# Three of the first chunk's residual steps on GpSimd instead of VectorE, with a new order of the work around them

### What is the reference?

```python
def block(x, ...):                                     # x: (4, 1024, 256), fp32
    xn = layernorm(x)                                  # no weight or bias
    return x + attn(xn) + tree(xn)

def attn(x):                                           # x is the xn of above
    x_res = x
    xn = layer_norm(x, ln_sc_w, ln_sc_b)
    y = silu(xn @ fc_w + fc_b)
    s = sconv(xn)                                      # layer_norm(h.real, ln_in_w, ln_in_b)
    x = s * y + x_res                                  # the residual that the change acts on
    ff = silu(layer_norm(x, ln_ffn_w, ln_ffn_b) @ fc1_w + fc1_b) @ fc2_w + fc2_b
    return x + ff

def sconv(x):                                          # running sums over the 1024 positions
    ln_phazor = (x @ phz_w + phz_b) * scale * 1j - 0.001
    row = exp(running sum of ln_phazor, first position left out)
    h = row * cumulative_sum(x / row) + exp(running sum of ln_phazor) * (lci_re + 1j * lci_im)
    return layer_norm(h.real, ln_in_w, ln_in_b)

def tree(x):                                           # 8 levels, 255 routers, 256 leaves
    gate = sigmoid((x @ Wq.T) @ routers.T)
    leaf_prob = product of gate or 1 - gate along each root-to-leaf path
    return (leaf_prob @ leaf_values) @ Wout_w.T + Wout_b
```

### Which lines change?

For the first chunk, y times shift, y times weight and the addition of x*q move to GpSimd, each as two instructions of 128 x 512. The scaling of x by q, which was part of the second of these on VectorE, becomes four ScalarE instructions (`weighted_residual(0)`). The lists of calls of GpSimd, ScalarE, VectorE and TensorE are put in a new order over the first three chunks; among other things TensorE's `fold_leaves` now stands behind `h_transpose(0, 0)` instead of ahead of `gate_product(0)`. The later parts of the lists are left out below; they are permutations of the same calls.

```diff
--- before.py
+++ after.py
@@ -330,6 +330,30 @@
                     pool.wait_ge(xn2_ready, 2 * c + 2)
                     pool.dma_start(x1[c % 2], x_chunks[c], accum_op=ALU.add).then_inc(x_added[c % 2], 16)
 
+            def over_half(row):
+                return row[:, :].unsqueeze(1).broadcast_to([P, T // 2, D])
+
+            def y_times_shift():
+                pool.wait_ge(y_ready, 2)
+                pool.wait_ge(rows_loaded, 32)
+                pool.wait_ge(gates_folded, 1)
+                for j in range(2):
+                    part = half(j, T)
+                    g.tensor_tensor(y_shift[:, part, :], y_tok[:, part, :], over_half(inner_b_row), ALU.mult).then_inc(y_shifted, 1)
+
+            def y_times_weight():
+                pool.wait_ge(y_shifted, 2)
+                for j in range(2):
+                    part = half(j, T)
+                    g.tensor_tensor(y_tok[:, part, :], y_tok[:, part, :], over_half(inner_w_row), ALU.mult).then_inc(y_weighted, 1)
+
+            def start_residual():
+                pool.wait_ge(y_shifted, 2)
+                pool.wait_ge(xq_ready, 1)
+                for j in range(2):
+                    part = half(j, T)
+                    g.tensor_tensor(x1[0][:, part, :], x1[0][:, part, :], y_shift[:, part, :], ALU.add).then_inc(x1_started, 1)
+
             def tree_top(c):
                 if has(c):
                     pool.wait_ge(tanh_ready, c + 1)
@@ -350,17 +374,20 @@
             norm0_scale(0)
             norm0_ratio(0)
             norm0_scale(1)
+            y_times_shift()
+            y_times_weight()
             norm0_ratio(1)
             tree_top(0)
             norm_h_scale(0)
+            start_residual()
+            norm0_scale(2)
             norm_1_scale(0)
-            norm0_scale(2)
             tree_top(1)
             norm_h_scale(1)
+            norm0_ratio(2)
+            norm_1_scale(1)
             add_x(0)
-            norm0_ratio(2)
             norm0_scale(3)
-            norm_1_scale(1)
             tree_top(2)
             norm_h_scale(2)
             for s in range(4, N + 3):
@@ -440,6 +467,8 @@
                 if has(c):
                     act.wait_ge(ln0_q, 2 * c + 2)
                     wait(act, out_done, 2 * (c - 1))
+                    if c == 0:
+                        act.wait_ge(leaves_folded, 1)
                     if c == 1:
                         act.wait_ge(hid_bias_mm, 1)
                         act.wait_ge(fc1_low, 1)
@@ -553,92 +582,93 @@
                 a.activation(leaf_h[:, :, :], leaf_ps, ACT.Copy, scale=1.0 / LEAVES).then_inc(leaf_w_high, 1)
 
             vector_columns()
-            phase_weight_high()
             normalise0(0, 0)
             normalise0(0, 1)
+            phase_weight_high()
             x_high(0, 0)
+            x_high(0, 1)
             y_weight_high()
-            x_high(0, 1)
             x_affine(0, 0)
             x_affine(0, 1)
+            copy_routers()
             hidden_weight_high()
             round_turns(0, 0)
+            absolute(0, 0)
+            gate_weight_high()
+            sine(0, 0)
             round_turns(0, 1)
-            copy_routers()
-            absolute(0, 0)
+            silu_y(0, 0)
             cosine(0, 0)
-            silu_y(0, 0)
-            sine(0, 0)
+            silu_y(0, 1)
+            normalise0(1)
+            absolute(0, 1)
+            cosine(0, 1)
+            sine(0, 1)
             copy_leaves()
-            absolute(0, 1)
-            gate_weight_high()
-            cosine(0, 1)
-            silu_y(0, 1)
-            sine(0, 1)
-            normalise0(1)
             gates(0)
             x_high(1, 0)
-            output_weight_high()
             x_high(1, 1)
             x_affine(1, 0)
+            x_affine(1, 1)
             leaf_weight_high()
-            x_affine(1, 1)
+            output_weight_high()
...
@@ -861,34 +891,15 @@
             def over_tokens(row):
                 return row[:, :].unsqueeze(1).broadcast_to([P, T, D])
 
-            def y_times_shift(c):
-                dve.wait_ge(y_ready, 2 * c + 2)
-                dve.wait_ge(rows_loaded, 32)
-                dve.wait_ge(gates_folded, 1)
-                v.tensor_tensor(y_shift, y_tok, over_tokens(inner_b_row), ALU.mult).then_inc(y_shifted, 1)
-
-            def start_residual(c):
-                dve.wait_ge(y_shifted, 1)
-                dve.wait_ge(ln0_q, 2 * c + 2)
-                dve.wait_ge(leaves_folded, 1)
-                for t in range(T):
-                    ins = v.scalar_tensor_tensor(out=x1[c][:, t, :], in0=xn_t[c][:, t, :], scalar=q_t[c][:, t:t + 1],
-                                                 in1=y_shift[:, t, :], op0=ALU.mult, op1=ALU.add)
-                ins.then_inc(x1_started, 1)
-
-            def y_times_weight(c):
-                dve.wait_ge(y_shifted, 1)
-                v.tensor_tensor(y_tok, y_tok, over_tokens(inner_w_row), ALU.mult).then_inc(y_weighted, 1)
-
             def inner_times_y(c, k):
-                dve.wait_ge(y_weighted, 1)
+                dve.wait_ge(y_weighted, 2)
                 dve.wait_ge(hn_ready, done(c, k))
                 part = half(k, T)
                 v.tensor_tensor(hn[:, part, :], hn[:, part, :], y_tok[:, part, :], ALU.mult).then_inc(z_ready, both(k))
 
             def finish_residual(c, k):
                 dve.wait_ge(z_ready, done(c, k))
-                dve.wait_ge(x1_started, 1)
+                dve.wait_ge(x1_started, 2)
                 part = half(k, T)
                 v.tensor_tensor(x1[c][:, part, :], x1[c][:, part, :], hn[:, part, :], ALU.add).then_inc(x1_ready, both(k))
 
@@ -911,7 +922,7 @@
             def first_residual(c):
                 if has(c):
                     dve.wait_ge(z_ready, 2 * c + 2)
-                    dve.wait_ge(xq_ready, c)
+                    dve.wait_ge(xq_ready, c + 1)
                     v.tensor_tensor(x1[c % 2], x1[c % 2], hn, ALU.add).then_inc(x1_ready, 2)
 
             def output(c):
@@ -998,111 +1009,108 @@
             x_parts(0)
             scale_phase_weight()
             negated_im()
+            x_sums(1)
             phase_weight_low()
-            x_sums(1)
-            x_parts(1)
             x_low(0, 0)
             x_low(0, 1)
             y_weight_low()
             head_biases()
+            x_parts(1)
             turn_sum(0, 0)
             turn_sum(0, 1)
             fraction(0, 0)
             hidden_weight_low()
+            times_sine(0, 0)
             fraction(0, 1)
+            gate_weight_low()
             times_cosine(0, 0)
-            times_sine(0, 0)
+            sine_sum(0, 0)
             cosine_sum(0, 0)
-            gate_weight_low()
-            sine_sum(0, 0)
-            y_times_shift(0)
+            turned_sine(0, 0)
+            turned_cosine(0, 0)
             times_cosine(0, 1)
-            turned_sine(0, 0)
-            y_times_weight(0)
+            add_parts(0, 0)
             times_sine(0, 1)
-            turned_cosine(0, 0)
+            cosine_sum(0, 1)
             sine_sum(0, 1)
-            cosine_sum(0, 1)
+            turned_cosine(0, 1)
+            turned_sine(0, 1)
             x_low(1, 0)
-            turned_cosine(0, 1)
-            add_parts(0, 0)
-            turned_sine(0, 1)
+            add_parts(0, 1)
             x_low(1, 1)
-            add_parts(0, 1)
-            start_residual(0)
+            x_sums(2)
             h_row_sums(0)
+            x_parts(2)
             turn_sum(1, 0)
+            hidden_biases()
             h_row_parts(0)
-            output_weight_low(0)
             turn_sum(1, 1)
             tree_bottom(0)
             inner_times_y(0, 0)
             fraction(1)
+            inner_times_y(0, 1)
             finish_residual(0, 0)
-            hidden_biases()
-            inner_times_y(0, 1)
+            output_weight_low(0)
+            finish_residual(0, 1)
             x1_row_sums(0, 0)
-            finish_residual(0, 1)
+            times_sine(1)
+            x1_row_sums(0, 1)
+            output_weight_low(1)
+            x1_row_parts(0)
...
@@ -1337,63 +1345,63 @@
                     ins = t_.matmul(leaf_ps[:, b, :], ones[0:2, :], bias_in, start=False, stop=True)
                 ins.then_inc(leaves_folded, 1)
 
+            spread_scale()
             transpose_vectors()
-            spread_scale()
             x_transpose(0, 0)
             x_transpose(0, 1)
+            routers_transpose()
             bias_of_head()
             phase_product(0, 0)
-            routers_transpose()
             phase_product(0, 1)
+            fold_gates()
             y_product(0, 0)
-            y_product(0, 1)
             pe.wait_ge(routers_copied, 1)
             leaves_transpose()
-            fold_gates()
-            fold_leaves()
+            y_product(0, 1)
             gate_product(0)
+            bias_of_hidden()
             x_transpose(1)
-            bias_of_hidden()
             pe.wait_ge(leaves_copied, 1)
             h_transpose(0, 0)
```

(150 more changed lines are left out.)

### Where does the old version spend its time?

One profiled execution on the slowest core, in us unless ns is written; L12 is line 12 of the kernel. 1 busy time (PEld: TensorE's weight loads), 2 busy tenths in 40 slices (PEclk: granted clock), 3 DMA queues, 4 the chain that ended last, 5 costly groups with the idle time before them and its releaser, 6 DMA issues.

```text
span 351.1 us, 6041 instructions
## 1 busy us (share of the span) xinstructions
PE 328.3 (93%) x2191; PEld 296.7 (84%) x2191; DVE 302.8 (86%) x560; ACT 236.7 (67%) x405; POOL 141.5 (40%) x201
## 2 busy tenths in 40 slices
PE   1898965999999999999999999999999999999996
PEld 0686855879898999889998999899989998999995
DVE  4789999999999998999989998999899969973412
ACT  2686548657985879577966887668867684855421
POOL 3401722495328444651496056625364226320000
PEclk9999696999999999999999999999999999999999
DMA  6931000103010501050103200050005000603101
GB/s 217 297 118 60 0 3 0 60 3 61 0 62 0 122 0 63 0 121 0 62 1 82 40 2 0 21 101 2 1 1 121 2 0 0 121 0 63 62 0 60
DMA packets 15812, 16.91 MB, mean 48 GB/s; under 512 B 581, under 2 KB 15463, under 8 KB 15783
## 3 DMA queue, kind: packets, MB, share of 16 engines
q1 hardware_dynamic: 11408, 12.06, 10.5%
q0 software_dynamic: 4320, 4.46, 8.3%
q10 hardware_dynamic: 55, 0.02, 0.0%
HBM read 12.34 MB, written 4.19 MB: 47 GB/s over the span
## 4 chain that ended last, share of the span: by engine, by line
PE 66%; DVE 6%; issue 2%; ACT 1%; DVEq 0%; ACTq 0%
PE out_ps L1152 28%; PE hid_ps L1152 20%; PE slot_b L1152 12%; PE slot_a L1159 3%; PE slot_a L1165 1%; PE slot_b L1159 1%; DVE hl L752 1%; DVE ss L794 1%; DVE cx L830 1%; PE slot_b L1196 1%; DVE sc L794 1%; DVE cx L843 0%; DVE x_sums L697 0%; DVE late L928 0%; ACT hh L508 0%
## 5 line engine op out<-in xcount | busy, mean ns | idle before, releaser
L503 ACT ACTIVATE late<-hid_ps,hid_b 128x512 f32<-128x512 f32 x64 | 43.8, 685 | 53.7 <-PE hid_ps L1152 38.1
L1152 PE MATMUL out_ps<-fc_h,hh 128*128 128x256 f32 x256 | 72.7, 284 | 0.4 <-DVE hl L752 0.2
L1152 PE MATMUL out_ps<-fc_l,hh 128*128 128x256 f32 x256 | 72.0, 281 | 0.0
L1152 PE MATMUL out_ps<-fc_h,hl 128*128 128x256 f32 x256 | 71.7, 280 | 0.0
L752 DVE TENSOR_TENSOR hl<-late,hh 128x512 fp32r<-128x512 f32 x64 | 43.9, 688 | 16.2 <-ACT hh L508 16.1
L1152 PE MATMUL hid_ps<-x2h,fc_h 128*128 128x512 f32 x128 | 52.1, 407 | 0.3 <-DVE x2l L752 0.3
L1152 PEld LDWEIGHTS out_ps<-fc_h,hh 128*128 128x128 f32 x256 | 48.1, 188 | 3.4 <-DVE hl L752 1.7
L1152 PE MATMUL hid_ps<-x2h,fc_l 128*128 128x512 f32 x128 | 50.5, 394 | 0.0
L1152 PE MATMUL hid_ps<-x2l,fc_h 128*128 128x512 f32 x128 | 50.4, 394 | 0.0
L1152 PEld LDWEIGHTS out_ps<-fc_l,hh 128*128 128x128 f32 x256 | 48.2, 188 | 1.4
L1152 PEld LDWEIGHTS out_ps<-fc_h,hl 128*128 128x128 f32 x256 | 48.3, 189 | 0.0
(11 more groups left out here) (169 smaller groups left out, 971.7 us busy)
## 6 DMA issues: line engine op xcount, KB each, us to landing
x_t<-in_L_attn_x_dram SPq DMA_DIRECT2D x8, 512.0 KB, 3.3
late<-in_L_attn_x_dram POOLq DMA_DIRECT2D x8, 512.0 KB, 6.7
out_dram<-late SPq DMA_DIRECT2D x7, 512.0 KB, 3.1
late<-in_L_attn_fc_w_dram SPq DMA_DIRECT2D x2, 1024.0 KB, 10.7
out_dram<-late SPq DMA_DIRECT2D x2, 256.0 KB, 2.2
late<-in_L_attn_phz_w_dram SPq DMA_DIRECT2D x1, 256.0 KB, 4.5
late<-in_L_attn_fc_w_dram SPq DMA_DIRECT2D x1, 256.0 KB, 6.4
late<-in_L_ffn_Wq_dram SPq DMA_DIRECT2D x1, 256.0 KB, 12.1
```

What stands on the lines that cost most here:

```text
L503: a.activation(hid[m % 2], hid_ps[:, m % 2, :], ACT.Silu, bias=hid_b[:, m:m + 1]).then_inc(hid_ready, 1)
L1152: ins = t_.matmul(dst, w, m, start=start and i == 0, stop=stop and i == len(terms) - 1, skip_group_check=True)
```

### How fast was the old version?

| | before |
|---|---|
| median of 3 runs | 352.87 us (352.74 to 355.04) |
| profiled execution, own time | 353.24 us |
| its span in the trace | 351.1 us |
| TensorE matmul busy | 328.3 us (93%) |
| VectorE busy | 302.8 us (86%) |
| ScalarE busy | 236.7 us (67%) |
| GpSimd busy | 141.5 us (40%) |

### What did the forecast say?

The prediction took VectorE to bound where the change acts, with TensorE dense from 110 us on. It summed 352.9 - 4.0 + 2.0 = 350.9 us, 8 times in 10 between 347.5 and 355.0.

### Did it help?

Change in run time: +1.5%.

| | before | after |
|---|---|---|
| median | 353.96 us (4 runs, 352.74 to 355.11) | 359.44 us (4 runs, 357.61 to 360.16) |
| after / before | | 1.0154, 95% interval 1.0112 to 1.0197 |
| profiled execution, own time | 353.24 us | 357.61 us |
| its span | 351.1 us | 355.8 us |
| TensorE matmul busy | 328.3 us | 329.7 us |

What follows compares the result with a forecast made beforehand.

Steps and rivals of the forecast that it cites:

- The bound: Where the change acts, VectorE binds, busy 5.00 us of 5.00 from 50 to 55 us; TensorE dense from 110 us.
- What the move takes away: Three first-chunk steps off VectorE, 1.20, 1.22 and 1.77 us, ahead of the first feed-forward product: about 4.0 us saved with overlap.
- The charge for GpSimd in VectorE's way: On VectorE, waits on GpSimd or on its late results: about 2 us added.
- the 1.15 us that it was estimated to take on GpSimd: One half of 512 on GpSimd, by the slope of smaller products, 1.9 ns an element; some 7 us for six.
- this shut-out: Each GpSimd half shuts VectorE out for its whole length: 7 us of waits against 4 us, about 356 us; no separate chance.
- the GpSimd instruction that it cited: Evidence that GpSimd and VectorE obstruct each other: 128x4 took 4.13 us on GpSimd while VectorE ran tile operations.
- The new order: Reordered calls move work VectorE must do anyway; the tree is freed earlier, counted as nothing since VectorE binds.
- the fold of the leaves: Moved behind the gate product, it frees the tree earlier; counted as nothing.

### Why was the prediction wrong?

The forecast was 350.9 us, a gain of 2 us, between 347.5 and 355.0. The kernel went from 353.96 to 359.44 us (ratio 1.0154, interval 1.0112 to 1.0197). There are two causes, and each was shown by undoing it and by doing it alone: GpSimd's six halves held VectorE up for 6.2 us, more than the 4.1 us of work taken off it, and a transposition moved ahead on TensorE started VectorE's dense stretch 3.2 us late.

**The bound was named rightly.** The prediction held that VectorE binds where the change acts: after the change it is busy 4.97 us of 5.00 from 50 to 55 us, TensorE 3.34. TensorE is dense from 110 us on (242.31 of 246.00 us busy). So what VectorE loses early is mostly seen at the end.

**What the move takes away was sized rightly, 4.0 us.** With the three steps given back to VectorE they took 1.20, 1.22 and 1.65 us there.

**The charge for GpSimd in VectorE's way, 2 us, was the first wrong step.** It was set without a working, and it came to 6.2 us. While GpSimd works on a 128x512 half, one VectorE instruction takes 1.67 to 1.75 us instead of 0.69, or 2.26 instead of 1.26 for a scan: six halves, six long instructions, about 1.03 us each. A half costs VectorE nearly the 1.15 us that it was estimated to take on GpSimd, and a pair of halves costs more than the 1.20 to 1.65 us in which VectorE does the step itself. So the move is a loss of 2 to 3 us: with the steps back on VectorE and the new order kept, the kernel took 357.10 us instead of 359.44; with the move alone in the old order, 357.08 us against 353.79. It isn't lateness of GpSimd's results: after the change VectorE has no wait at all between 28 and 60 us in the trace, and four GpSimd products that nobody reads, added to the old kernel, lengthened four VectorE instructions by 3.3 us together and the kernel by 2.6 us.

The Trainium skill, page "SBUF — State Buffer", section "Who interferes with whom", says that VectorE and GpSimd share a pair of ports as an exclusive lock, and that a VectorE instruction with two SBUF inputs contends with a GpSimd instruction that reads SBUF, while one with at most one SBUF input, outside the two-port modes, doesn't. The trace agrees: all the long instructions read two SBUF operands, and the row sums of x, with one, took 1.39 us at 44.97 us with GpSimd's tree products running through them, against 1.40 us at 59.37 us in the trace before, with GpSimd idle from 59.51 us on.

The prediction did name this shut-out, each half shutting VectorE out for its whole length, as the strongest way to the slow side, at about 356 us; the move alone measured 357.1 us. Its sum charged 2 us all the same, it gave a time slower by over 1% a chance of 0.15, and no row that it named tells the two apart: the GpSimd instruction that it cited, 4.13 us for 128x4 beside VectorE tile operations, shows GpSimd held up and not VectorE. The change as a whole, at 359.44 us, went past this way too, by the second step.

**The new order was counted as nothing; that was the second wrong step.** The reason given was that it only moves work that VectorE must do anyway. But TensorE's order sets when VectorE can begin. The transposition of the tree's routers was moved ahead of the head's bias and the first phase product on TensorE. It waits 3.0 us for a load, and every later call in TensorE's list waits with it; VectorE's first fraction of turns, which needs the phase product and begins the dense stretch, came at 24.66 us instead of 21.50. This moved call, in plain sight in the diff, is not in the prediction, which names the fold of the leaves, a later call. With the transposition and ScalarE's copy of it put back, the kernel took 355.33 us, 4.1 us less; with the transposition alone moved ahead in the old kernel, 357.99 us against 353.70.

**Together.** With both undone and the rest of the new order kept, 354.26 us against 353.70, ratio 1.0013 (0.9977 to 1.0049): the two account for the loss, up to 0.5 us (interval 0.8 us faster to 1.7 us slower). They don't add up exactly: alone, in the old order, they cost 2.6 and 4.0 us by the ratios, and the change 5.4 us. How much of that is overlap and how much the width of the intervals is open.

One more share isn't separated. TensorE's granted clock, as a mean over the span in parts of 2.4 GHz, was 0.971 in the trace after and 0.981 in the trace before. With the routers put back and GpSimd keeping the steps, ten executions at clocks from 0.971 to 0.985 all took 355.07 to 355.99 us, so there it made no difference that can be seen; with both undone, executions took 352.52 us at 0.985 and 357.69 us at 0.966. So a part of the 5.5 us may go with the clock. It does not account for the lengthened instructions or the late start, which the traces show directly.

### What carries over to other kernels?

Work taken off a dense VectorE and given to GpSimd can only be a gain as far as VectorE meanwhile runs instructions that GpSimd does not block; no run here shows such a gain. Beside dense VectorE instructions with two SBUF operands, charge VectorE the full time of each GpSimd instruction, here 1.04 us for a 128x512 product, against the 0.6 us that it would need for the same half. When a change comes with a new order, follow the first moved call on each engine that can wait for a load: here it delayed all the calls behind it in TensorE's list, and the kernel by some 4 us.

### What did the runs show of the hardware that was not expected?

GpSimd's hold on VectorE is about as long as GpSimd's own work on the instruction, not a small tax on it: 1.04 us for each half of a product with two operands, which the slope of GpSimd's smaller products (0.31 us for 128x64, 0.43 us for 128x128) puts at 1.15 us, and 0.84 us where both operands were the same row. Once GpSimd's first half had begun, the next came between each two VectorE instructions, four times in a row in four different kernels. The other way round also occurs. In the trace before, a GpSimd instruction of 128x4 took 4.13 us from 69.09 us on, while VectorE ran instructions with two SBUF operands back to back, none of them lengthened. It ended at 73.22 us, just after VectorE had gone on, at 73.04 us, to an instruction that reads one of its operands from PSUM; with the four spare products added, the same 4.13 us ended in the same way, at 76.51 us after 76.33. Why GpSimd was let in between the instructions in one stretch and not in the other is open.
